# Four expert results moved from the counted main loop into its run-out, and the router's small steps spread apart

## The chip, the cores and the metric

The kernel runs on the 8 cores of one Trainium2 chip, one launch, with no data passed between the cores. The metric is the device time of the slowest core in microseconds (us). Engines are named TensorE (PE), VectorE (DVE), ScalarE (ACT), GpSimd (POOL) and SyncE (SP, which only starts transfers); PEld is TensorE's weight load.

## The reference

The input is 8 sequences of 512 tokens by 128 features. Two pre-normalised layers follow, and only the first sees a mixture of experts:

```
x = x + attention0(layernorm(x))      # 16 heads of 8, softmax over 512 tokens
x = x + experts(layernorm(x))         # 8 experts, top-1, capacity counted over all 4096 tokens
x = x + attention1(layernorm(x))
x = x + gated_fp4(layernorm(x))       # silu(gate) * up, down; values rounded to an fp4 grid
```

In the expert layer the router's logits give a softmax; the largest probability is the gate and its index the expert. A token is kept if its place among all earlier tokens that chose the same expert is below the capacity, 512. A kept token gets `gate * (relu((gate * x) W1[e] + b1[e]) W2[e] + b2[e])`.

## The kernel before

**Who does what.** Each core finishes one sequence (unit 0, OWN) and needs the router's choices of the other seven (units 1 to 7) only for the count, so it computes layer-0 attention and the router of all eight sequences itself. Unit 8 (LAST) is its own sequence again in layer 1, with the gated layer behind it.

**The steps.** A table written by hand, SCHEDULE, gives each piece of work a step; every engine walks the steps in order and does its share of each. A unit has U = 64 steps and unit n starts at step 64n, so units 0 to 7 fill steps 0 to 511; this is the main loop. At each even step of it TensorE makes a pair of score tiles (L1168, tile ps_s) whose row maxima VectorE takes at the next step (L1383, negmax). The same scores are made a second time, turned and with the maxima subtracted, LAG = 26 steps later (L1164, tile ps_ring); ScalarE takes their exponential (L985, prob), and every fourth step TensorE multiplies a block of four with the values (L1184, tile ps_pv). The maxima reach the turned scores over GpSimd (negsplit: L658 to L668), a transposition on TensorE (neg, L1206), ScalarE (L995) and two transfers (L838).

**The run-out.** At steps 512 to 537 there are no first scores any more, but the last 26 turned tiles of unit 7 (13 pairs) are still to be made; the products with the values are done there in two halves, at each odd step. Then VectorE turns the attention's result (L1422, step 540), and projection (step 548), the last router (from step 550), count (step 644) and unit 8 follow.

**PSUM banks.** There are seven: a ring of three (ps_ring) and the two pairs of ps_s. While first scores are made, any other piece that TensorE fills (a projection, a transposition, an expert's hidden half) takes one turn in the ring of three, between the turned tiles; a turned tile that is to reuse a bank waits until its reader has copied it. From step 512 on, such pieces take one of the four ps_s banks, which the scores no longer need, and the ring is left to the turned tiles.

**Experts.** For unit 0 the steps are: top (135, VectorE also makes `shifted`), gate (ScalarE's exponential L1048, then VectorE's sum L1512 and reciprocal L1514), xg (gate times the normalised tokens, on GpSimd, L733), tally (143, VectorE's own_mask), maskT and xgT (four transpositions each, L1287 and L1099, with copies by ScalarE L1059, L1060, L1015), sixteen pieces h from step 176 to step 368 (L1295), and eight pieces y, numbered (t, a) for token tile t and experts 4a to 4a+3: a = 0 starts with the bias product (L1303), then four products (L1305; each is two instructions in the trace). VectorE's "gated" reads the y bank 3 steps later: L1533 (scale) for a = 0, L1537 (scale and add) for a = 1. The y of tiles 2 and 3 are made at step 549.

**Other work in the run-out.** VectorE and GpSimd turn the weights of the gated layer into fp4 values there: wscale (513), wval (515, GpSimd L945), wmagic (526, VectorE L1368, L1370), wround (528, GpSimd L950, L952, L954), centre (530, VectorE L1544 to L1554). The router of unit 6 is done in the same steps (L1459 to L1504).

Of the kernel before, what the change touches and what calls it, by code (L numbers as in the profile page):

```python
# [18 lines left out]
U = H * NT  # L19
# [45 lines left out]
OWN, LAST = 0, CORES  # L65
# [32 lines left out]
ROUTE_BESIDE = [(112, ("stats", 2)), (114, ("ln", 2)), (128, ("xT", 2)), (136, ("logits",)), (141, ("top",)),  # L98
                (144, ("equal",)), (146, ("rank",)), (148, ("argmax",)), (150, ("tally",))]

EXPERTS = [(138, ("gate",)), (140, ("xg",)), (144, ("maskT",)), (144, ("xgT",))]
HSTEP = ([2 * U + at for at in (48, 52)] + [n * U + at for n in (3, 4) for at in (4, 12, 16, 48, 52)]
         + [5 * U + at for at in (4, 12, 16, 48)])
EXPERTS += [(at, ("h", n // 2, n % 2)) for n, at in enumerate(HSTEP)]

YSTEP = {(t, a): (5 * U + 52, 6 * U + 12, 6 * U + 48, 6 * U + 52)[2 * t + a] if t < 2 else (LAST - 1) * U + 101
         for t in range(NT) for a in range(2)}
EXPERTS += [(at, ("y", *n)) for n, at in YSTEP.items()]
EXPERTS += [(at + (13 if n[0] > 1 else 3), ("gated", *n)) for n, at in YSTEP.items()]

# [55 lines left out]
def pieces_of(unit):  # L166
    if unit == OWN + 1:
# [9 lines left out]
            + ([] if unit == LAST else ROUTE_OWN if unit == OWN else ROUTE if unit == LAST - 1 else ROUTE_BESIDE)  # L177
            + (EXPERTS + LATER if unit == OWN else []) + (WEIGHTS if unit == LAST - 1 else []) + WARM.get(unit, []))

# [22 lines left out]
def turned_at(step):  # L202

    for unit in UNITS:
        u = step - (LAST_LAG if unit == LAST else LAG) - START[unit]
        if 0 <= u < U:
            return unit, u
    return None
# [167 lines left out]
def two_layers(nc, x, wq0, wk0, wv0, wp0, bp0, wr, br, w1, b1, w2, b2,  # L376
               wq1, bq1, wk1, bk1, wv1, bv1, wo1, bo1, wg, wu, wd, earlier, out):
    with ExitStack() as ctx:
        def sb(name, shape, dt=F32):
            return ctx.enter_context(nc.sbuf_tensor(name, shape, dt))  # L380
# [68 lines left out]
        xg = sb("xg", [P, NT, D])  # L449
        xgT = sb("xgT", [P, T])  # L450
# [19 lines left out]
        expl = sb("expl", [P, NT, E])  # L470
        esum = sb("esum", [P, NT])
        gate = sb("gate", [P, NT])
# [492 lines left out]
        def _(act):  # L965
# [8 lines left out]
            for step in STEPS:  # L974
                at = turned_at(step)
# [10 lines left out]
                for piece, unit in AT_STEP[step]:  # L986
                    kind, side = piece[0], BANK.get((piece, unit), 0)
# [51 lines left out]
                    if kind == "logits" and logits_turned(unit):  # L1039
# [2 lines left out]

                            act.wait_ge(logits_ready, unit - 1)
                        sc.activation(logitT[:], ps[:, 0:P], ACT.Identity, bias=br_column[:]).then_inc(ps_copied, 1)
                    if kind == "gate":

                        act.wait_ge(shifted_ready, 1)
                        sc.activation(expl[:], shifted[:], ACT.Exp).then_inc(expl_ready, 1)  # L1048
# [637 lines left out]
```

## Time and profile before

| | |
|---|---|
| median of 3 runs | 531.98 us (531.86 to 532.34) |
| the profiled execution: its time, its span (slowest core, core 2) | 532.78 us, 531.1 us |
| spans of the eight cores | 527.2 to 531.1 us |
| granted TensorE clock, mean of a core | 0.980 to 0.994 |
| busy: PE, DVE, ACT, POOL | 477.9, 451.3, 354.7, 194.5 us |
| largest groups: negmax L1383, prob L985, turned scores L1164, scores L1168, values L1184 | 344.9, 309.7, 190.0, 188.3, 157.1 us |

The span is the time from a core's first to its last instruction; the profiled execution is one run and was 0.8 us above the median of the timed ones. A busy time is what the instructions of an engine took together; TensorE's ends are modelled, so its share is an upper value. "Idle before" an instruction is put down to what released it.

### The profile page before, as it was taken

To read this page: it belongs to the slowest core of one execution; us is meant where nothing else is said; L and a number is where in the kernel's file an instruction comes from. 1 tells how busy PE (TensorE), PEld (TensorE's weight loads), DVE (VectorE), ACT (ScalarE), POOL (GpSimd) and SP (SyncE) were. 2 spreads that over 40 slices of the span, in tenths; PEclk is the share of its full clock that TensorE was granted. 3 is DMA by queue.
4 is the path that set the end of the run, shared out by engine and by line. 5 is a ranking of instruction groups with operands and counts; after the bars stand their busy time and mean duration, and the time that the engine had idled before them with its cause. 6 is when DMAs were issued, how large, how long until landed. Compare 5 with 4: busy or idle time off the path is not lost.

```text
span 531.1 us, 9866 instructions; the slowest of 8 cores (527.2 to 531.1 us)
## 1 busy us (share of the span) xinstructions
PE 477.9 (90%) x3178; PEld 156.3 (29%) x3178; DVE 451.3 (85%) x666; ACT 354.7 (67%) x739; POOL 194.5 (37%) x350
## 2 busy tenths in 40 slices
PE   7789999988999999999999999898887966888975
PEld 3122222222332232323223222321222731111533
DVE  5798999987999999999999989899979448884485
ACT  3038887877788878878887777688786121878221
POOL 5827135512643273164328225501145033111123
PEclk9799999999999999999999999999999899799999
DMA  1442320132032103202410320121000005000000
GB/s 40 99 81 80 82 44 21 34 75 46 3 76 45 36 11 77 65 6 70 91 36 7 82 48 22 31 62 44 2 6 9 1 5 116 1 4 3 0 2 20
DMA packets 25698, 21.00 MB, mean 40 GB/s; under 512 B 8296, under 2 KB 23216, under 8 KB 25648
## 3 DMA queue, kind: packets, MB, share of 16 engines
q1 hardware_dynamic: 24688, 19.59, 16.0%
q10 hardware_dynamic: 960, 0.79, 0.7%
q8 instruction: 26, 0.43, 0.4%
q14 instruction: 24, 0.20, 0.1%
HBM read 4.43 MB, written 0.26 MB: 9 GB/s over the span
## 4 chain that ended last, share of the span: by engine, by line
PE 61%; DVE 16%; issue 11%; ACT 6%; POOLq 3%; DMA 2%; POOL 1%; DVEq 0%; SPq 0%; ACTq 0%
PE ps_pv L1184 21%; PE ps_ring L1164 19%; DVE negmax L1383 7%; ACT prob L985 5%; PE ps_s L1168 5%; PE ps_ring L1248 4%; PE ps_ring L1295 2%; PE ps_ring L1237 2%; PE ps_ring L1257 2%; PE ps_ring L1099 2%; DVE stats L1402 1%; PE ps_ring L1206 1%; PE ps_ring L1305 1%; PE ps_pv L1105 1%; POOLq L683 1%
## 5 line engine op out<-in xcount | busy, mean ns | idle before, releaser
L1383 DVE TENSOR_REDUCE negmax<-ps_s 128x2 f32<-128x1024 f32 x288 | 344.9, 1212 | 31.6 <-PE ps_s L1168 26.3
L985 ACT ACTIVATE prob<-ps_ring 128x512 f32<-128x512 f32 x576 | 309.7, 604 | 66.2 <-PE ps_ring L1164 60.5
L1164 PE MATMUL ps_ring<-qkx 64*128 64x512 bf16 x576 | 190.0, 387 | 17.5 <-ACT prob L985 5.9
L1168 PE MATMUL ps_s<-qkx 64*128 64x512 bf16 x576 | 188.3, 390 | 5.6 <-DMA qkx<-parts 3.4
L1184 PE MATMUL ps_pv<-prob,vx 128*32 128x512 f32 (+1 forms) x1248 | 157.1, 579 | 3.7 <-ACT prob L985 1.3
L1164 PEld LDWEIGHTS ps_ring<-qkx 64*128 64x128 bf16 x576 | 42.4, 93 | 184.1 <-issue 86.0
L658 POOL TENSOR_TENSOR negparts<-negmax,one 128x16 bf16<-128x16 f32 (+1 forms) x40 | 10.1, 252 | 190.0 <-DVE negmax L1383 171.8
L1105 PE MATMUL ps_pv<-zeros,identb 128*128 128x512 bf16 x151 | 43.2, 412 | 12.8 <-POOL identb L855 2.6
L1168 PEld LDWEIGHTS ps_s<-qkx 64*128 64x128 bf16 x576 | 40.4, 93 | 14.6 <-DVE negmax L1383 6.5
L995 ACT ACTIVATE negT<-ps_ring 64x128 bf16<-64x128 bf16 (+1 forms) x38 | 10.2, 270 | 44.6 <-PE ps_ring L1206 44.6
L1184 PEld LDWEIGHTS ps_pv<-prob,vx 128*32 128x32 f32 x1248 | 25.5, 108 | 44.6 <-issue 28.8
L1105 PEld LDWEIGHTS ps_pv<-zeros,identb 128*128 128x128 bf16 x151 | 13.4, 101 | 34.6 <-issue 21.5
L1422 DVE STREAM_TRANSPOSE pv_turned<-ps_pv 128x512 f32<-128x512 f32 x18 | 12.7, 706 | 12.3 <-PE ps_pv L1184 12.3
L899 POOL TENSOR_SCALAR var_eps<-moments 128x4 f32<-128x4 f32 x17 | 4.0, 235 | 47.4 <-DVE moments L1409 47.3
L660 POOL TENSOR_TENSOR qk_rest<-qk_f,parts 128x512 f32<-128x512 f32 x15 | 17.3, 1156 | 7.6 <-ACT qk_f L1029 5.4
L901 POOL TENSOR_TENSOR rstd<-var_eps,power 128x4 f32<-128x4 f32 x17 | 17.6, 1033 | 2.5
L668 POOL TENSOR_TENSOR parts<-qk_rest,parts 128x512 bf16<-128x512 f32 x15 | 17.4, 1159 | 2.5 <-issue 2.5
L658 POOL TENSOR_TENSOR parts<-qk_f,one 128x512 bf16<-128x512 f32 x14 | 14.6, 1039 | 5.8 <-ACT prob L985 5.0
L696 POOL TENSOR_TENSOR xn<-xc,rstd 128x512 f32<-128x512 f32 x14 | 14.5, 1039 | 2.3 <-issue 0.5
L1206 PEld LDWEIGHTS ps_ring<-identb,negparts 128*128 128x128 bf16 x38 | 3.6, 96 | 34.9 <-issue 25.8
L1237 PE MATMUL ps_ring<-wo,oT 128*128 128x128 f32 x64 | 12.0, 318 | 0.4 <-DVE oT L1438 0.4
L1029 ACT ACTIVATE qk_f<-ps_ring 128x256 f32<-128x256 f32 x28 | 11.0, 393 | 1.6 <-PE ps_ring L1248 1.6
(241 smaller groups left out, 438.7 us busy)
## 6 DMA issues: line engine op xcount, KB each, us to landing
qkx<-parts SPq DMA_DIRECT2D x204, 64.0 KB, 2.0
x_before<-in_x SPq DMA_DIRECT2D x8, 256.0 KB, 2.9
qkx<-negT SPq DMA_DIRECT2D x72, 8.0 KB
w_sb<-in_w SPq DMA_DIRECT2D x2, 512.0 KB
qkx<-zeros SPq DMA_DIRECT2D x28, 32.0 KB, 1.9
qkx<-parts ACTq DMA_DIRECT2D x12, 64.0 KB, 2.2
out<-prob SPq DMA_DIRECT2D x2, 128.0 KB, 1.8
raw<-in_wd SPq DMA_DIRECT2D x1, 176.0 KB, 3.2
```

Of the source, the lines that this page charges most:

```text
L658: op.tensor_tensor(part(0), src, one[:].to_broadcast(list(src.shape)), ALU.mult).then_inc(done, 1)
L660: op.tensor_tensor(rest, src, part(0), ALU.subtract)
L668: op.tensor_tensor(part(2), rest, part(1), ALU.subtract).then_inc(done, 1)
L901: gp.tensor_tensor(rstd[:, n, :], var_eps[:, n, :], power[:], ALU.pow)\
L985: sc.activation(prob[:, b % P_RING, hh, :], ps_side[bank], ACT.Exp).then_inc(copied[bank], 1)
L1105: te.matmul(ps_pv[:], identb[:], zeros[:], start=True, stop=True)
L1164: te.matmul(ps_side[bank], kx[slot][rows, h2, P * kt:P * (kt + 1)], qx[slot][rows, h2, :], start=True, stop=True).then_inc(filled[bank], 1)
L1168: last = te.matmul(out, q, k, start=True, stop=True)
L1184: last = te.matmul(ps_pv[SQUARE * hh:SQUARE * (hh + 1), cols], window(unit % 2, kt, HG * g + hh), prob[:, b % P_RING, hh, cols], start=(g ...
L1237: last = te.matmul(ps[:, P * t:P * (t + 1)], oT[:, P * t:P * (t + 1)], wo[layer][:], start=True, stop=True)
L1248: te.matmul(ps[:, tokens_of(piece)], wqk[layer]["qk".index(kind)][:], xT[:, tokens_of(piece)], start=True, stop=True)\
L1383: ve.tensor_reduce(negmax[:, unit % 2, u + 1 - PAIR:u + 1], ps_s[pair_place(unit, u)][:], X, ALU.max, negate=True).then_inc(max_done, 1)
```

## The change

Two tables are edited, and one piece of ScalarE's gets a name of its own. The exponential of the own gate (now `expl`) is put at step 137, two steps ahead of VectorE's sum (139); before, both stood at step 138. xg moves from step 140 to 141, maskT from 144 to 145, and xgT from 144 to 154, so that the two transpositions no longer follow each other. The y pieces of tiles 0 and 1 move from steps 372, 396, 432 and 436, in units 5 and 6, to steps 517, 523, 528 and 533 in the run-out; their "gated" pieces follow 3 steps behind each, as before.

```
-EXPERTS = [(138, ("gate",)), (140, ("xg",)), (144, ("maskT",)), (144, ("xgT",))]
+EXPERTS = [(137, ("expl",)), (139, ("gate",)), (141, ("xg",)), (145, ("maskT",)), (154, ("xgT",))]
...
-YSTEP = {(t, a): (5 * U + 52, 6 * U + 12, 6 * U + 48, 6 * U + 52)[2 * t + a] if t < 2 else (LAST - 1) * U + 101
+YSTEP = {(t, a): tuple((LAST - 1) * U + at for at in (69, 75, 80, 85))[2 * t + a] if t < 2 else (LAST - 1) * U + 101
           for t in range(NT) for a in range(2)}
 EXPERTS += [(at, ("y", *n)) for n, at in YSTEP.items()]
 EXPERTS += [(at + (13 if n[0] > 1 else 3), ("gated", *n)) for n, at in YSTEP.items()]
...
-                    if kind == "gate":
+                    if kind == "expl":

                         act.wait_ge(shifted_ready, 1)
                         sc.activation(expl[:], shifted[:], ACT.Exp).then_inc(expl_ready, 1)
```

## Rows read from the trace of the kernel before

**Rows 1.** The page: engine, busy us (share of the span), instructions.

```profile
PE 477.9 (90%) x3178; PEld 156.3 (29%) x3178; DVE 451.3 (85%) x666; ACT 354.7 (67%) x739; POOL 194.5 (37%) x350
```

**Rows 2.** Timeline, VectorE, units 5, 6, 7: start, us, instruction, idle before.

```profile
288.00 2.50 DVE L1383 TENSOR_REDUCE negmax<-ps_s 128x2 f32<-128x1024 f32 x2
292.26 0.34 DVE L1533 TENSOR_SCALAR routed<-ps_ring,gate 128x128 f32<-128x128 f32 x1
293.43 2.55 DVE L1383 TENSOR_REDUCE negmax<-ps_s 128x2 f32<-128x1024 f32 x2 [0.83 <-PE ps_s L1168]
...
307.67 1.23 DVE L1383 TENSOR_REDUCE negmax<-ps_s 128x2 f32<-128x1024 f32 x1
...
316.06 3.88 DVE L1383 TENSOR_REDUCE negmax<-ps_s 128x2 f32<-128x1024 f32 x3
...
336.74 1.19 DVE L1383 TENSOR_REDUCE negmax<-ps_s 128x2 f32<-128x1024 f32 x1
...
343.21 2.55 DVE L1383 TENSOR_REDUCE negmax<-ps_s 128x2 f32<-128x1024 f32 x2 [0.83 <-PE ps_s L1168]
...
357.44 1.22 DVE L1383 TENSOR_REDUCE negmax<-ps_s 128x2 f32<-128x1024 f32 x1
...
364.29 3.48 DVE L1383 TENSOR_REDUCE negmax<-ps_s 128x2 f32<-128x1024 f32 x3
...
383.96 5.81 DVE L1383 TENSOR_REDUCE negmax<-ps_s 128x2 f32<-128x1024 f32 x5
```

**Rows 3.** Timeline, TensorE and ScalarE, around y (0, 0) in unit 5.

```profile
289.13 0.49 PE L1303 MATMUL ps_ring<-b_sb,chosenT 128*128 128x128 f32 x2
289.46 1.06 PE L1305 MATMUL ps_ring<-w_sb,hidden 128*128 128x128 f32 x8
290.45 0.39 PE L1164 MATMUL ps_ring<-qkx 64*128 64x512 bf16 x1
...
290.87 1.09 ACT L985 ACTIVATE prob<-ps_ring 128x512 f32<-128x512 f32 x2 [0.76 <-PE ps_ring L1164]
...
292.75 0.37 PE L1164 MATMUL ps_ring<-qkx 64*128 64x512 bf16 x1 [0.71 <-DVE routed L1533]
```

**Rows 4.** Timeline, the gate and the own mask, steps 138 to 148.

```profile
115.21 0.18 DVE L1512 TENSOR_REDUCE esum<-expl 128x4 f32<-128x32 f32 x1 [0.58 <-ACT expl L1048]
...
119.31 0.23 POOL L899 TENSOR_SCALAR var_eps<-moments 128x4 f32<-128x4 f32 x1 [2.54 <-DVE moments L1409]
...
122.83 1.22 DVE L1383 TENSOR_REDUCE negmax<-ps_s 128x2 f32<-128x1024 f32 x1 [1.24 <-PE ps_s L1168]
...
124.24 0.22 POOL L668 TENSOR_TENSOR negparts<-negrest,negparts 128x16 bf16<-128x16 f32 x1 [0.16 <-issue]
...
125.44 1.22 DVE L1383 TENSOR_REDUCE negmax<-ps_s 128x2 f32<-128x1024 f32 x1 [1.39 <-PE ps_s L1168]
```

**Rows 5.** Timeline, ScalarE and TensorE in the run-out.

```profile
398.56 8.48 ACT L985 ACTIVATE prob<-ps_ring 128x512 f32<-128x512 f32 x16
...
402.16 0.57 PE L1164 MATMUL ps_ring<-qkx 64*128 64x512 bf16 x2
...
403.40 0.39 PE L1164 MATMUL ps_ring<-qkx 64*128 64x512 bf16 x2
```

**Rows 6.** Busy time of each engine in the run-out (PE first; clock, transfers last).

```profile
391.95:407.10 15.15, 13.44 (x140) 4.40 (x136) 11.61 (x20) 14.23 (x29) 9.11 (x8) 1.00 0.04 11
```

**Rows 7.** Timeline, the end of the run-out.

```profile
399.17 0.75 DVE L1368 TENSOR_SCALAR wmagic<-wval 128x1152 uint32<-128x1152 uint32 x1
...
406.38 2.15 POOL L954 TENSOR_TENSOR wval<-wval,wscale 128x1152 f32<-128x1152 f32 x1
406.65 1.93 DVE L1501 TENSOR_TENSOR mask<-behind,first 128x32 f32<-128x32 f32 x1
407.10 1.07 PE L1184 MATMUL ps_pv<-prob,vx 128*32 128x256 f32 x16 [0.60 <-ACT prob L985]
...
408.83 0.71 DVE L1422 STREAM_TRANSPOSE pv_turned<-ps_pv 128x512 f32<-128x512 f32 x1
```

More of the change, by code:

```diff
@@ L99 @@
                 (144, ("equal",)), (146, ("rank",)), (148, ("argmax",)), (150, ("tally",))]
-EXPERTS = [(138, ("gate",)), (140, ("xg",)), (144, ("maskT",)), (144, ("xgT",))]
+EXPERTS = [(137, ("expl",)), (139, ("gate",)), (141, ("xg",)), (145, ("maskT",)), (154, ("xgT",))]
 HSTEP = ([2 * U + at for at in (48, 52)] + [n * U + at for n in (3, 4) for at in (4, 12, 16, 48, 52)]
@@ L104 @@
 EXPERTS += [(at, ("h", n // 2, n % 2)) for n, at in enumerate(HSTEP)]
-YSTEP = {(t, a): (5 * U + 52, 6 * U + 12, 6 * U + 48, 6 * U + 52)[2 * t + a] if t < 2 else (LAST - 1) * U + 101
+YSTEP = {(t, a): tuple((LAST - 1) * U + at for at in (69, 75, 80, 85))[2 * t + a] if t < 2 else (LAST - 1) * U + 101
          for t in range(NT) for a in range(2)}
@@ L1044, in _ @@
                         sc.activation(logitT[:], ps[:, 0:P], ACT.Identity, bias=br_column[:]).then_inc(ps_copied, 1)
-                    if kind == "gate":
+                    if kind == "expl":
                         act.wait_ge(shifted_ready, 1)
```

## The prediction

> **What bounds the kernel.** I read the page first: TensorE and VectorE are both busy most of the span [rows 1], so an average does not say which sets the pace, and I went to the stages that the diff touches. In the main loop VectorE's row maxima follow each other without a gap where nothing else is in the ring: five in 5.81 us, 1.16 each [rows 2]. There VectorE is the limit, and a piece put between costs its own VectorE time and whatever makes the next scores late. In the run-out the limit is ScalarE: sixteen exponentials in one unbroken run of 8.48 us, 0.53 each [rows 5], with no maxima left to take. Units 5 and 6 are thus paced by VectorE and TensorE together, the run-out by ScalarE with TensorE close behind. The change takes TensorE work from the first stage and puts it into the second.
>
> **What the moved y pieces give back in units 5 and 6.** I compare starts of the maxima at the same place of a unit, with a y and without one. Reference for steps 50 to 56 of a unit: unit 7, which has neither h nor y there, needs 3 x 1.16 = 3.49 us for three maxima [rows 2]. Unit 5, with y (0, 0) at its step 52, needs 293.43 - 288.00 = 5.43: 1.94 more, of which I count 1.9, since an h piece at step 48 stays. Unit 6, with (1, 0) and (1, 1), needs 343.21 - 336.74 = 6.47: 2.98 more. For (0, 1) at step 12 of unit 6 the five maxima from 307.67 to 316.06 take 8.39, the same five of unit 7, 357.44 to 364.29, take 6.85: 1.54 more. The sum is 1.9 + 3.0 + 1.5 = 6.4 us for four pieces. That is more than their work, and the rows show why: TensorE makes y in 1.32 us ahead of the next pair (289.13 to 290.45), so VectorE waits; then the second turned pair wants the bank that y fills, and TensorE sits idle 0.71 until the routed instruction has read it, which VectorE reaches only behind another maximum [rows 3]; VectorE waits 0.83 for the scores after that [rows 2]. The 0.34 of the routed instruction is real VectorE work in the loop, 4 x 0.34 = 1.4; the remaining 5.0 is waiting. The pieces that stay in the ring keep their order, so I see no new wait there.
>
> **What they cost in the run-out.** TensorE's work is 1.32 for each a = 0 and, by the eight products alone, 1.06 for each a = 1 [rows 3]: 4.76 us. The banks are of ps_s, so no turned tile waits for VectorE's read. What counts is how far each turned pair is ahead of ScalarE. The pair at 402.16 is read by the ninth of the sixteen exponentials, at 398.56 + 8 x 0.53 = 402.80; the next, at 403.40, by the eleventh, at 403.86 [rows 5]. From the start of a pair to its first exponential ScalarE needs at least 0.42 (290.45 to 290.87, ScalarE idle before) [rows 3]. So the margins alternate: 0.22 and 0.04 us. In the order of TensorE, (0, 0) stands before a pair with 0.22, (0, 1) before one with 0.04, (1, 0) and (1, 1) before ones with 0.22. They are two or three pairs apart, and a ring of three can hold no larger lead, so each meets a margin that is full again: 1.10 + 1.02 + 1.10 + 0.84 = 4.06 us in which ScalarE stands idle.
>
> Not all of it lengthens the run-out. The last product with the values ends at 407.10 + 1.07 = 408.17, but VectorE's turn starts at 408.83 [rows 7]: VectorE is late, as its mask took 1.93 beside GpSimd's last rounding of the weights. With 4.06 more the values end at 412.2. VectorE's queue then: gated (0, 1) stands ahead of wmagic and waits for its y. With pairs 1.06 apart that y starts near 399.0 + 1.1, and gated ends near 401.6, so wmagic, and with it GpSimd's three roundings, start 2.4 later than at 399.17 [rows 7]. The last rounding ends at 408.53 + 2.4 = 410.9, mask with it, and tally and the last gated add 0.6: 411.5, before 412.2. So the late VectorE is covered from then on and 0.55 of the 4.06 is regained: the run-out grows by 3.5. Gated (0, 0), (1, 0) and (1, 1) lie within ScalarE's time; if that cover were gone they would cost 0.34 each. Behind them in VectorE's queue wait the router of unit 6, which nobody needs before the count, and the weights, used after step 550.
>
> On that last step a rule bears. The row has a 32-column comparison take 1.93 us, to the end of GpSimd's instruction [rows 7]. The Trainium skill, "SBUF — State Buffer", section "Who interferes with whom", says that such a VectorE instruction with both inputs in SBUF and a GpSimd one exclude each other for the whole instruction. By that rule, the trace agrees, 411.5 is a hard floor for VectorE's turn; if the two merely shared, mask would be done 2 us sooner and the floor would be TensorE's own, 2.5 us of growth.
>
> **The router's small steps.** VectorE now waits 0.58 for the exponential [rows 4]; at step 139 it is done long before, so this goes. The waits of 1.24 and 1.39 behind maskT and xgT [rows 4] are another matter. The first goes, since one transposition leaves the ring. But the pair after it stands behind the maxima's transposition (neg), and that behind GpSimd: from 119.31, when the moments of unit 3 came, to 124.24 + 0.22 GpSimd is occupied without a break, and it is the moments that started it [rows 4]. They come 0.58 earlier through the gate. So the 1.24 is caught again by the next wait and the gain there is 0.6, with 0 and 3.2 (0.58 + 1.24 + 1.39) as the ends. xg a step later falls into GpSimd's idle 2.54. xgT at step 154 is new among turned pairs: four fp32 instructions, by the ten of a y in 1.32 about 0.5 of TensorE; between 0 and 0.6, I take 0.4. Net gain 0.2, between -0.6 and 3.2.
>
> **Sum.** -6.4 - 0.2 + 3.5 = -3.1 us. Against the profiled execution: 532.78 - 3.1 = 529.7. The median of the runs shown is 0.8 below it: **528.9 us**, 0.6% faster. A measurement of this kernel can tell about 0.2% (1.06 us) from no change.
>
> **Rivals.**
> - *The run-out absorbs more.* TensorE is busy 13.44 of 15.15 us there [rows 6]; if all 1.71 idle were filled, 4.76 would cost 3.05, less 0.55, and VectorE's floor makes it 2.7. Sum -3.9, 528.1; with the early gain at its upper end up to 3 us more. Against it: the idle time is in pieces of which the ring lets TensorE use only one. 0.17.
> - *A y costs as much there as in the loop,* 1.6 each, because a starved ScalarE and TensorE need several pairs to find their rhythm again: growth 6.4 - 0.55 = 5.9, sum -0.7, 531.3. For it: the loop turned 1.32 of work into 1.5 to 1.9. Against it: the bank wait of the loop is absent. 0.13.
> - *Slower: the loop's waiting is only handed on.* If the 5.0 us of waiting in units 5 and 6 were caused by something that comes anyway (the neg chain over GpSimd, the same that catches the gain at step 147), only the 1.4 of VectorE work would come back: -1.4 - 0.2 + 3.5 = +1.9, 533.9. It decides once less than 2.2 of the 6.4 is returned. Against it: unit 7 has the same neg chain and no waiting. 0.07.
> - *The change does little of what it says:* gate and masks trade one wait for another and xgT costs its full 0.6, with a refund of half (3.2): 532.2. 0.05.
> - The forecast: 0.58, by itself 527.9 to 530.2.
>
> From these: faster 0.80 (forecast, the first rival and a part of the second), same 0.12, slower 0.08. The range runs from 527.0, a part of the first rival's extra gain, to 531.0, just short of the second: 527.0 to 531.0.
>
> **What would show it.** Right: in units 5 and 6 no routed instruction, and the three maxima after step 50 in about 3.5 us; in the run-out ScalarE's run broken four times by 0.8 to 1.1 us, each before a turned pair; VectorE's turn starting without wait behind mask, some 3.5 us later relative to the first run-out pair; after that all as before. At steps 138 to 148 no wait for expl, one short one before the pair of step 146, and still a wait before that of step 148. Wrong: if the maxima of units 5 and 6 keep their gaps, or if the breaks sum to more than 6 us or less than 3, or if VectorE's queue, not the values, releases the turn.

## The result, and the profile after

The changed kernel takes 529.88 us (529.64 to 530.51, six runs), the kernel before 531.92 in the same sessions (531.42 to 533.13): ratio 0.9953, 95% interval 0.9942 to 0.9963, so 0.47% faster: 2.5 us by the ratio, 2.0 by the medians. Forecast were 3.1 us and 528.9; the time lies in the range. Every ratio here leaves executions out in which the chip itself was disturbed, so it can differ a little from that of two medians.

Profiled, the slowest core is core 1 with 528.4 us. The page's busy times have hardly moved from [rows 1]:

```profile
PE 475.4 (90%) x3178; PEld 154.5 (29%) x3178; DVE 451.1 (85%) x666; ACT 354.5 (67%) x739; POOL 194.6 (37%) x350
```

The work is the same, and only its waiting moved. So I measured stages on all eight cores, each from the start of one VectorE instruction to the start of another (differences of starts in the trace, us):

| stage | before | after | forecast |
|---|---|---|---|
| steps 136 to 192 (gate, masks, xgT) | 44.26 on all | 44.21 on cores 2, 4, 5, 6; 45.48 to 45.54 on 0, 1, 3, 7 | -0.2 |
| unit 5 from step 50 to its end | 11.30 | 9.73 | -1.9 |
| unit 6 | 49.77 | 45.23 | -4.5 |
| last maximum to the turn of the attention's result | 17.14 | 20.53 | +3.5 |
| of it, up to the end of the last exponential | 15.36 | 19.34 | +4.06 |
| of it, from there to the turn | 1.78 | 1.19 | -0.55 |
| turn to unit 8's first maximum | 30.78, core 2: 32.43 | 30.63 | 0 |

The remaining stages agree within the spread of the cores, but for unit 7 on core 1, which took 0.3 more; why is not known. That spread is widest behind unit 8's first maximum, 87.98 to 89.80 us before and 88.92 to 89.80 after. Except where a range or a core is given, the cores differ by less than 0.1 in a stage of the table.

**Units 5 and 6.** VectorE's timeline on core 1 (start, us, instruction, idle before), the places of [rows 2]:

```profile
289.61 3.64 DVE L1383 TENSOR_REDUCE negmax<-ps_s 128x2 f32<-128x1024 f32 x3
293.45 2.57 DVE L1383 TENSOR_REDUCE negmax<-ps_s 128x2 f32<-128x1024 f32 x2 [0.20 <-PE ps_s L1168]
...
307.70 1.22 DVE L1383 TENSOR_REDUCE negmax<-ps_s 128x2 f32<-128x1024 f32 x1
...
314.54 2.54 DVE L1383 TENSOR_REDUCE negmax<-ps_s 128x2 f32<-128x1024 f32 x2
...
335.22 6.03 DVE L1383 TENSOR_REDUCE negmax<-ps_s 128x2 f32<-128x1024 f32 x5
```

Where y (0, 0) stood, three maxima now need 3.84 us in place of 5.43; where (0, 1) stood, five need 6.84 in place of 8.39; where the other two stood, five follow one another in 6.03, where three took 6.47 (the first three of the five take 3.46, to 338.68). The waits of 0.83 are gone.

**The run-out.** ScalarE and TensorE on core 1, with the places of [rows 5]:

```profile
391.77 1.06 PE L1305 MATMUL ps_s<-w_sb,hidden 128*128 128x128 f32 x8
392.76 0.39 PE L1164 MATMUL ps_ring<-qkx 64*128 64x512 bf16 x2
393.18 2.07 ACT L985 ACTIVATE prob<-ps_ring 128x512 f32<-128x512 f32 x4 [1.08 <-PE ps_ring L1164]
...
397.38 3.22 ACT L985 ACTIVATE prob<-ps_ring 128x512 f32<-128x512 f32 x6 [0.91 <-PE ps_ring L1164]
...
401.72 2.06 ACT L985 ACTIVATE prob<-ps_ring 128x512 f32<-128x512 f32 x4 [1.12 <-PE ps_ring L1164]
...
404.77 2.06 ACT L985 ACTIVATE prob<-ps_ring 128x512 f32<-128x512 f32 x4 [0.99 <-PE ps_ring L1164]
```

ScalarE's unbroken run has four breaks, of 1.08, 0.91, 1.12 and 0.99, together 4.10. Each ends 0.42 after a turned pair starts, and each pair stands behind a y. The end of it, VectorE and GpSimd on core 1, answers to [rows 7]:

```profile
397.13 0.35 DVE L1537 SCALAR_TENSOR_TENSOR routed<-ps_s,gate,routed 128x128 f32<-128x128 f32 x1 [1.07 <-PE ps_s L1305]
397.40 0.75 DVE L1368 TENSOR_SCALAR wmagic<-wval 128x1152 uint32<-128x1152 uint32 x1
...
404.62 2.15 POOL L954 TENSOR_TENSOR wval<-wval,wscale 128x1152 f32<-128x1152 f32 x1
...
404.68 0.34 DVE L1533 TENSOR_SCALAR routed<-ps_s,gate 128x128 f32<-128x128 f32 x1
...
405.14 1.67 DVE L1501 TENSOR_TENSOR mask<-behind,first 128x32 f32<-128x32 f32 x1
...
408.03 0.72 DVE L1422 STREAM_TRANSPOSE pv_turned<-ps_pv 128x512 f32<-128x512 f32 x1 [0.46 <-PE ps_pv L1184]
```

Gated (0, 1) waits 1.07 for its y and wmagic stands behind it, as forecast. GpSimd's last rounding and VectorE's mask still end together, at 406.8, but the values (L1184) are now the later, and VectorE waits 0.46 for them.

**The router's steps.** Busy times of two cores from 121 to 128 us (length; PE, PEld, DVE, ACT, POOL; granted clock; transfers), first core 1, then core 2:

```profile
121.00:124.00 3.00, 1.25 (x12) 0.16 (x8) 1.38 (x2) 1.84 (x4) 2.38 (x6) 1.00 0.00 0
124.00:128.00 4.00, 3.82 (x21) 1.07 (x21) 2.45 (x2) 2.83 (x6) 0.04 (x1) 0.67 0.09 21
```

```profile
121.00:124.00 3.00, 1.06 (x13) 0.21 (x5) 0.80 (x1) 1.36 (x4) 1.81 (x5) 1.00 0.00 0
124.00:128.00 4.00, 3.99 (x26) 1.30 (x24) 3.30 (x3) 3.66 (x8) 0.00 (x0) 1.00 0.17 37
```

Both cores were granted 1.00 up to 124 us and ran the same program, but on core 1 the clock then fell, to 0.67 on the mean of the next 4 us. What happened around it, core 1:

```profile
123.81 0.22 POOL L668 TENSOR_TENSOR negparts<-negrest,negparts 128x16 bf16<-128x16 f32 x1 [0.16 <-issue]
124.18 0.22 PE L1206 MATMUL ps_ring<-identb,negparts 128*128 128x128 bf16 x1 [1.93 <-POOL negparts L668]
...
125.01 1.23 DVE L1383 TENSOR_REDUCE negmax<-ps_s 128x2 f32<-128x1024 f32 x1 [2.45 <-PE ps_s L1168]
...
126.46 1.93 PE L1184 MATMUL ps_pv<-prob,vx 128*32 128x512 f32 x8
```

TensorE stood idle 1.93 us in one piece for GpSimd's negparts, then eight value products took 1.93 us where they take 1.06 or 1.07 at the full clock: the lower of the two levels, 1.2 GHz. Between 126 and 128 us the granted clock was 0.50. In the kernel before no core shows less than 1.00 from 121 to 130 us. There TensorE's waits are these, core 2:

```profile
122.37 0.39 PE L1164 MATMUL ps_ring<-qkx 64*128 64x512 bf16 x1 [0.46 <-ACT otherT L1060]
...
124.61 0.22 PE L1206 MATMUL ps_ring<-identb,negparts 128*128 128x128 bf16 x1 [0.86 <-POOL negparts L668]
```

A pair of scores and eight value products stand between the 0.46 and the 0.86; after the change both have become the one piece of 1.93. VectorE's two waits there, 1.24 and 1.39 [rows 4], are now 0.17 and 2.45. The ten traces of this case agree: the two kernels with the piece of 1.93 (the changed one and "router's steps alone" below) lose the clock there on 8 of their 16 cores, and the eight with 0.86 or 1.34 in its place on none of their 64. The 1.93 is there on the cores that keep their clock too, so what picks the cores is open.

**Behind the turn.** The kernel before had a loss of the same kind in another stage. Core 2, its slowest, needed 32.43 us from the turn to unit 8's first maximum, the others 30.78. Core 2 of the kernel before, TensorE and then the busy times from 411 to 415 us:

```profile
409.68 1.24 PE L1105 MATMUL ps_pv<-zeros,identb 128*128 128x512 bf16 x5 [1.52 <-DVE pv_turned L1422]
```

```profile
411.00:415.00 4.00, 3.72 (x19) 3.75 (x20) 1.70 (x7) 0.00 (x0) 0.00 (x0) 0.57 0.02 4
```

L1105 are filler products, zeros times an identity, put in to keep TensorE busy where it has no work. After the change the wait before them is shorter, since the turn stands closer behind the values; core 1:

```profile
408.89 1.24 PE L1105 MATMUL ps_pv<-zeros,identb 128*128 128x512 bf16 x5 [0.93 <-DVE pv_turned L1422]
```

No core of the changed kernel loses its clock there. Over the ten traces, the three kernels that wait 1.5 us or more at this place (before, router's steps alone, all y pieces at step 549) lose it on 11 of 24 cores, the seven others on none of 56.

### The profile page after: what moved, and what is told of

Its sections match the earlier page's. It is cut to its first block, busy times and chain, and to the rows that moved or that the text cites. A ratio compares the mean times of both kernels' runs of the same rounds, so it can differ in the third digit from the quotient of the medians.

```text
span 528.4 us, 9868 instructions; the slowest of 8 cores (525.4 to 528.4 us)
## 1 busy us (share of the span) xinstructions
PE 475.4 (90%) x3178; PEld 154.5 (29%) x3178; DVE 451.1 (85%) x666; ACT 354.5 (67%) x739; POOL 194.6 (37%) x350
## 4 chain that ended last, share of the span: by engine, by line
PE 61%; DVE 15%; issue 12%; ACT 5%; POOLq 3%; DMA 2%; POOL 1%; SPq 1%; DVEq 0%; ACTq 0%
PE ps_pv L1184 21%; PE ps_ring L1164 19%; DVE negmax L1383 8%; ACT prob L985 5%; PE ps_s L1168 4%; PE ps_ring L1248 4%; PE ps_ring L1099 2%; PE ps_ring L1295 2%; PE ps_pv L1105 1%; DVE stats L1402 1%; PE ps_ring L1257 1%; PE ps_ring L1237 1%; PE ps_s L1305 1%; SPq L826 1%; PE ps_ring L1206 1%
## 5 line engine op out<-in xcount | busy, mean ns | idle before, releaser
L1184 PE MATMUL ps_pv<-prob,vx 128*32 128x512 f32 (+1 forms) x1248 | 157.9, 582 | 3.5 <-ACT prob L985 1.2
L1105 PE MATMUL ps_pv<-zeros,identb 128*128 128x512 bf16 x151 | 41.4, 399 | 12.2 <-POOL identb L855 2.6
L1184 PEld LDWEIGHTS ps_pv<-prob,vx 128*32 128x32 f32 x1248 | 25.5, 109 | 43.9 <-issue 28.0
L1105 PEld LDWEIGHTS ps_pv<-zeros,identb 128*128 128x128 bf16 x151 | 13.2, 100 | 33.4 <-issue 20.0
L1015 ACT ACTIVATE xT<-ps_ring 128x512 f32<-128x512 f32 x9 | 5.4, 601 | 10.9 <-PE ps_ring L1099 10.9
L1248 PE MATMUL ps_ring<-xT,wk 128*128 128x256 f32 (+1 forms) x32 | 11.9, 453 | 0.7 <-issue 0.7
```

The lines of the kernel that those rows point to most:

```text
L1105: te.matmul(ps_pv[:], identb[:], zeros[:], start=True, stop=True)
L1184: last = te.matmul(ps_pv[SQUARE * hh:SQUARE * (hh + 1), cols], window(unit % 2, kt, HG * g + hh), prob[:, b % P_RING, hh, cols], start=(g ...
L1248: te.matmul(ps[:, tokens_of(piece)], wqk[layer]["qk".index(kind)][:], xT[:, tokens_of(piece)], start=True, stop=True)\
```

## The experiments

Eight kernels ran, in two sessions of four; each is compared with the kernel before, run on the same chip in the same session (medians 532.63 and 532.87).

| kernel | median of the executions in the ratio, us | ratio to before (95%) |
|---|---|---|
| y pieces alone | 528.89 | 0.9930 (0.9916 to 0.9943) |
| router's steps alone | 534.69 | 1.0038 (1.0024 to 1.0051) |
| changed, xgT at step 147 | 528.41 | 0.9918 (0.9904 to 0.9932) |
| changed, maskT and xgT at step 144 | 527.83 | 0.9914 (0.9900 to 0.9928) |
| all y pieces at step 549 | 530.44 | 0.9955 (0.9937 to 0.9973) |
| y pieces behind the run-out | 524.55 | 0.9842 (0.9827 to 0.9858) |
| tally of unit 6 later | 531.33 | 0.9975 (0.9964 to 0.9985) |
| the last two together | 524.52 | 0.9845 (0.9828 to 0.9863) |

### The y pieces alone

```
-YSTEP = {(t, a): (5 * U + 52, 6 * U + 12, 6 * U + 48, 6 * U + 52)[2 * t + a] ...
+YSTEP = {(t, a): tuple((LAST - 1) * U + at for at in (69, 75, 80, 85))[2 * t + a] ...
```

> Only the four y pieces move to steps 517, 523, 528 and 533; gate, xg, maskT and xgT stay as in the kernel before. My theory (the y pieces bring all of the gain, and the router's part brought a loss through TensorE's clock): units 5 and 6 give back 6.1 us as in the changed kernel, the run-out grows by 3.4, no core shows a clock below 1.00 between 121 and 130 us, and the time is 2.8 us below before, about 529.1. Rival (the loss on four cores comes from the y pieces or is chance, and the router's part is neutral): the time is that of the changed kernel, 529.9, and some cores still need 1.3 us more in steps 136 to 192.

Measured: 0.9930, that is 3.7 us below before; units 5 and 6 as in the changed kernel (9.73, 45.23), the run-out 20.53, steps 136 to 192 in 44.26 on all eight cores. The y pieces bring more than the whole gain, and they don't touch the clock near step 147. The rival is out. The stages give only 2.9 of the 3.7 (1.6 + 4.5 + 0.15 - 3.4); the section on the prediction comes back to the rest.

### The router's steps alone

```
-EXPERTS = [(138, ("gate",)), (140, ("xg",)), (144, ("maskT",)), (144, ("xgT",))]
+EXPERTS = [(137, ("expl",)), (139, ("gate",)), (141, ("xg",)), (145, ("maskT",)), (154, ("xgT",))]
```

> Only the gate's, xg's, maskT's and xgT's steps are those of the change; the y pieces stay in units 5 and 6. My theory: cores on which the granted clock falls after the single long wait near step 147 lose 1.2 to 1.3 us, the others lose and gain nothing (0.6 won by the gate and the masks, 0.6 lost by xgT at step 154); with some cores of eight hit in each run, 0.5 to 1.2 us above before, about 532.8. Rival (the router's part is neutral on every core): 531.9, no clock below 1.00 in that stretch.

Measured: 1.0038, 2.0 us slower, more than I expected. Steps 136 to 192 take 45.47 to 45.57 us on cores 1, 3, 4 and 6, and 44.20 or 44.21 on the other four: other cores than in the changed kernel, the same two values. That is the 1.2 to 1.3 that was expected on some cores. Where the rest lies is not settled. From the turn to unit 8's first maximum six cores take 31.73 to 31.86, the other two 30.77 and 30.81, and three cores have both losses. Core 2 there, in a window from 409 to 413 us:

```profile
409.00:413.00 4.00, 3.38 (x14) 2.58 (x16) 1.59 (x5) 0.00 (x0) 0.00 (x0) 0.57 0.02 4
```

The clock falls there too, after TensorE's wait of 1.5 for the attention's turn. The kernel before has the same steps and the same wait there and shows the loss on core 2 alone, which was its slowest. Why six cores were hit in this execution and one in that of before is open, so the second loss can't be charged to the router's steps.

### Changed, xgT at step 147

```
-EXPERTS = [..., (145, ("maskT",)), (154, ("xgT",))]
+EXPERTS = [..., (145, ("maskT",)), (147, ("xgT",))]
```

> The changed kernel with xgT at step 147 in place of 154, where TensorE stands ahead of the maxima's transposition and waits 1.9 us for GpSimd. My theory (the length of TensorE's one long idle stretch lets the clock fall, and xgT at 154 costs 0.6 of TensorE in a place with no slack): the four transpositions fill the wait, the clock stays at 1.00 on all cores, steps 136 to 192 take 43.6 us on every core in place of 44.2 or 45.5, and the time is 1.2 to 1.8 us below the changed kernel, about 528.4. Rival (clock falls for another reason, such as the missing fill at step 144): cores at 45 us remain, time 529.3.

Measured: 0.9918; steps 136 to 192 in 43.62 to 43.64 us on every core, and the clock between 124 and 128 us is 1.00 on all. TensorE on core 2:

```profile
122.39 0.66 PE L1099 MATMUL ps_ring<-ident,xg 128*128 128x128 f32 x4
124.39 0.22 PE L1206 MATMUL ps_ring<-identb,negparts 128*128 128x128 bf16 x1 [1.34 <-POOL negparts L668]
```

The transpositions of xg stand in the wait, which is 1.34 in place of 1.93, and the clock stays. Against the 44.21 of the cores that kept their clock, the stage also shows what xgT cost at step 154: 0.58. Two things change here, xgT's place and the wait; the next kernel, which shortens the wait in another way, keeps the clock too.

### Changed, maskT and xgT both at step 144

```
-EXPERTS = [(137, ("expl",)), (139, ("gate",)), (141, ("xg",)), (145, ("maskT",)), (154, ("xgT",))]
+EXPERTS = [(137, ("expl",)), (139, ("gate",)), (141, ("xg",)), (144, ("maskT",)), (144, ("xgT",))]
```

> The changed kernel with maskT and xgT both back at step 144; gate's exponential, sum and xg keep their new steps, and the y pieces stay in the run-out. My theory: with both transpositions in one step TensorE's waiting is again cut in two, so the clock stays at 1.00; the gate's 0.6 is kept, since GpSimd's chain starts 0.6 earlier; 3.4 us below before, about 528.5, and steps 136 to 192 in 43.6 us. Rival (the gate's earlier exponential gains nothing by itself): the time of the kernel with the y pieces alone, and 44.26 us for these steps.

Measured: 0.9914; 43.62 to 43.65 us on every core. TensorE waits 0.46 and 0.86 there again, in two pieces, as in the kernel before. Against the kernel with the y pieces alone (44.26) the gate's exponential two steps ahead is worth 0.63 us in this stage; the two ratios, whose intervals overlap, would not show it. Separating maskT from xgT is worth nothing on top: with xgT at 147 the stage is as long as with both at 144, and in both TensorE's last wait is for GpSimd's negparts.

### All y pieces at step 549

```
-YSTEP = {(t, a): (5 * U + 52, 6 * U + 12, 6 * U + 48, 6 * U + 52)[2 * t + a] if t < 2 else (LAST - 1) * U + 101
+YSTEP = {(t, a): (LAST - 1) * U + 101
...
-EXPERTS += [(at + (13 if n[0] > 1 else 3), ("gated", *n)) for n, at in YSTEP.items()]
+EXPERTS += [(at + 13, ("gated", *n)) for n, at in YSTEP.items()]
```

> The kernel before with all four moved y pieces at step 549, beside those of tiles 2 and 3, and none in the run-out. My theory (the run-out is a good place only because TensorE has a little lead on ScalarE and VectorE was late there; after step 548 TensorE's y row is itself what the next transposition waits for): units 5 and 6 give back 6.1, the run-out stays 17.1 us, and the stretch from VectorE's last turn to unit 8's first maximum grows by TensorE's whole 4.8; 1.3 us below before. Rival (after step 548 the y pieces still hide behind VectorE's and GpSimd's normalisation): up to 6 us below before.

Measured: 0.9955. The run-out takes 17.14 again, and the stretch to unit 8's first maximum 34.63 to 34.67 on the four cores least held up, 3.9 more than before, where TensorE's whole 4.8 was expected: 0.9 of it does hide. The other four cores lose their clock there and take 35.70 to 36.27. Core 1, where the last y holds up the transposition of xn, the normalised tokens:

```profile
411.52 0.35 DVE L1537 SCALAR_TENSOR_TENSOR routed<-ps_ring,gate,routed 128x128 f32<-128x128 f32 x1
412.49 1.95 PE L1305 MATMUL ps_ring<-w_sb,hidden 128*128 128x128 f32 x16
415.44 0.60 PE L1099 MATMUL ps_s<-ident,xn 128*128 128x128 f32 x4
```

VectorE has done xn by 411.2 and is already at the gated pieces; TensorE reads it 4 us later. With 6.1 given back, the stages give 2.2, and 0.9955 (2.4 us) agrees.

### The y pieces behind the run-out

```
-EXPERTS = [(137, ("expl",)), (139, ("gate",)), (141, ("xg",)), (145, ("maskT",)), (154, ("xgT",))]
+EXPERTS = [(137, ("expl",)), (139, ("gate",)), (141, ("xg",)), (144, ("maskT",)), (144, ("xgT",))]
...
-YSTEP = {(t, a): tuple((LAST - 1) * U + at for at in (69, 75, 80, 85))[2 * t + a] if t < 2 else (LAST - 1) * U + 101
-         for t in range(NT) for a in range(2)}
+YSTEP = {(0, 0): 542, (0, 1): 543, (1, 0): 566, (1, 1): 562}
+YSTEP.update({(t, a): (LAST - 1) * U + 101 for t in (2, 3) for a in range(2)})
...
-EXPERTS += [(at + (13 if n[0] > 1 else 3), ("gated", *n)) for n, at in YSTEP.items()]
+EXPERTS += [({0: 547, 1: 577}.get(n[0], at + 13), ("gated", *n)) for n, at in YSTEP.items()]
...
-    LAST - 1: [(99, ("warm", 5, "turned")), (112, ("warm", 4, "rstd2")), (114, ("warm", 3, "xn2")),
-               (118, ("warm", 5, "logits"))],
+    LAST - 1: [(112, ("warm", 4, "rstd2"))],
```

> The changed kernel with both mask transpositions at step 144, y (0, 0) and (0, 1) at steps 542 and 543, while VectorE turns and scales the attention's result (in place of the five filler products at 547), y (1, 1) at 562 and y (1, 0) at 566 in place of fillers, the gated pieces at 547 and 577. My theory (what a y costs is what stands waiting for TensorE at its place): the run-out is 17.1 us again, the stretch to unit 8 stays within 0.3 of 30.6, and the time is 6.5 us below before. Rival (the y pieces cost their TensorE time wherever they stand near the end): 2 to 3 us below before.

Measured: 0.9842, 8.4 us below before, over three times what the change gained. Against the changed kernel it holds three edits, the y pieces' steps, the fillers that they replace, and maskT and xgT at step 144; the stages tell the last from the others. The run-out is 17.15, the stretch behind it 30.61 to 30.63 on all cores, steps 136 to 192 take 43.62 to 43.64. Core 1 at the end of the run-out:

```profile
400.12 1.07 PE L1183 MATMUL ps_pv<-prob,vx 128*32 128x256 f32 x16 [0.60 <-ACT prob L984]
401.12 0.49 PE L1302 MATMUL ps_ring<-b_sb,chosenT 128*128 128x128 f32 x2
401.45 1.95 PE L1304 MATMUL ps_ring<-w_sb,hidden 128*128 128x128 f32 x16
...
403.44 0.71 DVE L1437 STREAM_TRANSPOSE oT<-o_sb 128x512 f32<-128x512 f32 x1
404.30 1.13 PE L1236 MATMUL ps_ring<-wo,oT 128*128 128x128 f32 x8 [0.91 <-DVE oT L1437]
```

Both y pieces of tile 0 lie between the last values and the projection, where TensorE has nothing else while VectorE turns and scales; it still waits 0.91 behind them. The other two took the place of filler products. All four cost nothing that the stages show. These sum to 6.9 (1.6 + 4.5 + 0.6 + 0.15); the other 1.5 of the 8.4 is of the size of the loss that the kernel before shows behind the turn on core 2 (32.43 for 30.78), but that this makes it up in the timed executions was not measured by itself.

### The tally of unit 6 later

```
+    route_6 = [({"argmax": 165, "tally": 166}.get(piece[0], at), piece) for at, piece in ROUTE_BESIDE]
...
-            + ([] if unit == LAST else ROUTE_OWN if unit == OWN else ROUTE if unit == LAST - 1 else ROUTE_BESIDE)
+            + ([] if unit == LAST else ROUTE_OWN if unit == OWN else ROUTE if unit == LAST - 1 else route_6 if unit == LAST - 2 else ROUTE_BESIDE)
```

> The kernel before with one edit: the router's argmax and tally of unit 6 at steps 549 and 550 in place of 532 and 534. My theory (in the run-out's last microseconds VectorE's mask stands behind GpSimd's rounding and so makes the attention's turn late): from the last exponential to the turn 1.19 us in place of 1.78, and 0.6 us less time, or up to 1.5 less where the shorter wait of TensorE also keeps its clock up. Rival (the turn waits for the values anyway): 1.78 and no change.

Measured: 0.9975, 1.3 us. From the last exponential to the turn 1.19 on every core, as expected. Core 1:

```profile
406.39 0.27 DVE L1555 TENSOR_SCALAR bo_c<-bo,means 128x128 f32<-128x128 f32 x1
408.37 0.72 DVE L1423 STREAM_TRANSPOSE pv_turned<-ps_pv 128x512 f32<-128x512 f32 x1 [1.71 <-PE ps_pv L1185]
```

So in the kernel before it was VectorE's mask, one of the moved instructions, that made the turn late. But they now stand between x_after, the attention's output added to the tokens, and its statistics: the next stage is 31.22 to 31.25 on all cores, 0.45 above 30.78. The stages give 0.15. TensorE's wait before the fillers is 0.93, and that no core lost its clock there, as core 2 did in the kernel before, fits the rest of the 1.3.

### The last two together

> The two edits together, y pieces behind the run-out and the tally of unit 6 late. My theory: the gains add, the run-out takes 16.55 us, 7.1 us below before. Rival (with the tally gone the y pieces in TensorE's queue make the projection late): as the kernel with the late y pieces alone, 6.5 below.

Measured: 0.9845, the same as with the y pieces behind the run-out and no later tally. The run-out is 16.55 and the stretch behind it 31.06 to 31.08: 0.6 won and 0.45 given back. The gains don't add, though not by the rival's way: the kernel with the later tally gave back the same 0.45, and there it was VectorE's queue that took it, not TensorE's.

## Why the prediction held, and where it did not

- *Four y pieces give back 6.4 us:* 6.1 measured. The shortfall is unit 5's, 1.6 for 1.9: of it the wait of 0.20 still seen at 293.45 is left, which I put down to the h piece at step 48, as unit 6 now has neither the piece nor the wait at that place. Comparing with the same steps of unit 7 sized the rest to 0.1.
- *The run-out costs ScalarE 4.06 us in four breaks:* 3.98 to the last exponential, the breaks sum to 4.10. The margins of 0.22 and 0.04 were of the right size: 0.99 for 0.84 is the largest miss. The rivals that the run-out absorbs more (2.7) or costs as much as the loop (5.9) are both out.
- *0.55 of it comes back, as VectorE was late anyway:* 0.59. The kernel with the later tally shows the cause by itself. One of the signs contradicted the sum: it wanted the turn to start without a wait behind mask, while the sum had VectorE free at 411.5 and the values ready at 412.2. The sum was right, VectorE waits 0.46 for the values.
- *The router's part gains 0.2 net:* this is the step that was mis-sized, and of the wrong sign. Its parts held: the gate's 0.6 is 0.63; the 1.24 is caught by the next wait; xgT at step 154 costs 0.58, at the upper end of 0 to 0.6 rather than 0.4. That leaves 0.05 on four cores. What I did not see is that TensorE's two waits of 0.46 and 0.86 become one of 1.93, and that behind it the clock falls on four cores of eight, for another 1.3. The metric is the slowest core, so a loss on half of them can hardly stay hidden.
- *After that all as before:* this was missed too, and in the change's favour. By the stages of the forecast alone a core gains 2.9 us if it kept its clock near step 147 and 1.6 if it lost it; measured were 2.5. The slowest core went from 531.1 us (core 2 before) to 528.4 (core 1 after), and the 2.7 between them are 6.1 for the y pieces and 1.8 behind the turn, less 3.4 for the run-out, 1.3 near step 147 and 0.5 elsewhere. So two effects on the clock that the forecast did not have, one against the change and one for it, nearly cancel, and that 2.5 stands so near 3.1 is in part luck. The other kernels fit: the other six without the loss behind the turn beat the sum of their stages by 0.8 to 1.5 us, the one with all y pieces at step 549, which keeps it, by 0.2. Each trace shows one execution; for the timed ones this is inferred.
- *The bound of the slower rival* was far: it needed a refund below 2.2.

On the clock the rows come first: idle 1.93 us in one piece, then 0.50 granted. The Trainium skill, "TensorE: Matmul & The Clock Gate", section "What's actually happening", says that the gate is set by how busy the array has been recently; the traces agree, as with work put into the wait, or with the wait cut in two, every core kept 1.00.

## What to carry to other kernels

Before a wait is removed, look at which wait comes next and whether the two become one: here a gap of 1.93 us in place of 0.46 and 0.86 cost 1.3 where the removed wait, the gate's, was 0.6, and on some cores only. Look for such losses in the kernel before as well: one that a change happens to remove counts as its gain. For work that can be done at many places, price each place by what would stand waiting for it there: the same four pieces cost 6.1 us in the main loop, 3.4 in the run-out, 3.9 at step 549 and nothing between an engine's last output and the answer it waits for. Filler products that keep a clock up mark such places.

## What the runs showed of the hardware

- The same program with the same waits lost its clock on four of eight cores, not the same four in another kernel with the same steps. A loss is 1.3 us near step 147 and 1.0 to 1.7 in the stretch behind the turn. In ten traces it came behind idle pieces of TensorE of 1.93 and of 1.5 us or more (8 of 16 and 11 of 24 cores), and at these two places never behind pieces of 1.34 or less.
- A 32-column comparison of two SBUF tiles took 1.67 us where it takes 0.18, to the end of a GpSimd instruction, while the routed instruction that reads PSUM and started at 404.68, beside the same GpSimd instruction, kept its 0.34.
